# The last pair's list entries by one-hot products instead of scatters, lists and tile table kept on chip

## What was changed

The scatters into `slots` now cover seven pairs. For the last pair, each entry's place is split into a row (place modulo 128) and a column (expert and tile), both made into one-hot matrices; 24 products of 128x128 add up to the last pair's entries, 4 columns for each expert. VectorE makes all row one-hots and a third of the column one-hots between the steps of the tile table, ScalarE the other columns by Abs and Relu. `slots` is read into the room of a weight tile (`win_sb`, which now stays allocated), where the last pair's columns are merged with the part of the stored lists that shares a tile with them. The counts come from a product with the last pair's marks instead of GpSimd's sums. The tile table is still stored and read back, now within the layer's block, and the experts' block reads both from the chip. Of the pair before the last, four of its scatters move behind GpSimd's power for `rstd`.

```diff
-                    cuts = (0, 5, 12, 16, 3 * TOPK) if pairs(n) else (8, 11, 13, 21, 3 * TOPK)
+                    cuts = (0, 5, 12, 16, 3 * TOPK) if pairs(n) else (8, 11, 13, 17, 3 * TOPK)
...
-                    if listed_early(r):
+                    if r == PAIRS - 2:
                         list_places(r)
                         count_marks(r)
                         fill_lists(r, 0, 3 * TOPK)
...
+                for n in range(2):
+                    sp.wait_ge(scat[n], (PAIRS - n) // 2 * 3 * TOPK * 16)
+                sp.dma_start(lists[:, 0:SLOT_COLS], a["slots"].rearrange("(p c) o -> p (c o)", p=P)).then_inc(lists_in, 16)
                 sp.wait_ge(ready, 1)
...
                 sp.wait_ge(table_out, 16 * FIELDS)
+                sp.dma_start(tile_tab, a["tab"].rearrange("(o q) t -> o q t", o=1)).then_inc(tab_back, 16)
+                sp.wait_ge(tab_back, 16)
+                sp.wait_ge(merged, 1)
...
+                act.wait_ge(slot_done, PAIRS)
+                for j in range(1, 3):
+                    for q in range(TOPK):
+                        own.mark(nc.scalar.activation(apart[:, (j - 1) * TOPK + q], iota_p, ACT.Abs, bias=base[:, j, q:q + 1], scale=-1.0))
+                    own.wait()
+                    nc.scalar.activation(col_hot[:, j * TOPK:(j + 1) * TOPK], apart[:, (j - 1) * TOPK:j * TOPK], ACT.Relu,
+                                         bias=row_no[:], scale=row_neg[:]).then_inc(cols_act, 1)
...
-                pe.wait_ge(macc_done, PAIRS)
-                mm(counts, ones_b[:], macc[:], start=True, stop=True).then_inc(counted, 1)
+                mm(counts, ones_b[:], macc[:], start=True, stop=False)
+                for j in range(3):
+                    last = mm(counts, ones_b[:], mk[:, j], start=False, stop=j == 2)
+                last.then_inc(counted, 1)
+                for j in range(3):
+                    pe.wait_ge(hots_done, 2 * (j + 1))
+                    if j:
+                        pe.wait_ge(cols_act, j)
+                    for q in range(TOPK):
+                        last = mm(q_list[:, j], row_hot[:, j * TOPK + q], col_hot[:, j * TOPK + q], start=q == 0, stop=q == TOPK - 1)
+                last.then_inc(list_pe, 1)
...
+                def list_window():
+                    dve.wait_ge(consts, 3)
+                    own.step(v.tensor_scalar(row_no[:], tokf[:, 0:1], 1.0 - (PAIRS - 1) * 2.0 * SEQ, None, ALU.add))
...
+                    dve.wait_ge(before_pe, 1)
+                    own.step(v.tensor_copy(tile0i, counts_before))
...
+                def late_places():
...
+                    own.step(v.scalar_tensor_tensor(base[:], topf[:], float(LATE), hif[:], ALU.mult, ALU.add))
+                    v.tensor_tensor(base[:], base[:], on[:], ALU.add).then_inc(slot_done, 1)
...
+                def late_hots(u):
+
+                    j, q = (0, u) if u < TOPK + 2 else ((u - 4) // 2 - 2, (u - 4) % 2 + TOPK)
+                    if q < TOPK:
+                        v.tensor_scalar(col_hot[:, j * TOPK + q], iota_p, base[:, j, q:q + 1], row_no[:], ALU.is_equal, ALU.mult)
+                    else:
+                        r0 = j * TOPK + (q - TOPK) * (TOPK // 2)
+                        v.tensor_tensor(row_hot[:, r0:r0 + TOPK // 2], iota_p.unsqueeze(1).to_broadcast([P, TOPK // 2, P]),
+                                        posk[:, j, r0 - j * TOPK:r0 - j * TOPK + TOPK // 2].unsqueeze(2).to_broadcast([P, TOPK // 2, P]),
+                                        ALU.is_equal).then_inc(hots_done, 1)
+
+                def merge_lists():
+                    dve.wait_ge(list_pe, 1)
...
+                    dve.wait_ge(lists_in, 16)
...
+                    v.tensor_tensor(lists[:, SLOT_COLS:LIST_COLS], fresh, prior, ALU.add).then_inc(merged, 1)
...
+                    def step(ins):
+                        nonlocal hots
+                        done = own.mark(ins)
+                        if hots < TOPK + 6:
+                            late_hots(hots)
+                            hots += 1
+                        own.wait(done)
...
                 tile_table()
+                merge_lists()
...
-                sp.dma_start(tab[:], a["tab"].rearrange("(o q) t -> o q t", o=1)).then_inc(tab_in, 16)
-                sp.dma_start(slots[:], a["slots"].rearrange("(p c) o -> p (c o)", p=P)).then_inc(slots_in, 16)
```

More of the change, by code:

```diff
@@ L700 @@
 SLOT_COLS = E * EXP_TILES + 1
+LATE = 4
+LIST_COLS = SLOT_COLS + E * LATE
+assert E * LATE == P
 PAIRS = BATCH // 2
@@ L933, in ring_order, with build_layer @@
     return order
-def build_layer(nc, win, macc, head, thr, iters, a):
+def build_layer(nc, win, macc, head, thr, iters, lists, tile_tab, a):
     with ExitStack() as ctx:
@@ L1002, in build_layer @@
         fi = s.sb("fi", [P, FIELDS, 2], I32)
+        row_no = s.sb("row_no", [P, 1])
+        dummyf = s.sb("dummyf", [P, 1])
+        row_neg = s.sb("row_neg", [P, 1])
+        late_off = s.sb("late_off", [P, 3])
+        ts = s.sb("ts", [P, 2])
+        late = s.sb("late", [P, 2])
         words = prod[:, 0:8 * E].rearrange("p (k e) -> p k e", e=E)
@@ L1007, in build_layer @@
         ef, cs, neg, oppf, itf = (sm[:, 0:2], mx[:, 0:2], topf[:, 0, 0:2], topf[:, 1, 0:2], topf[0:1, 2, 0:1])
+        m1f = m1[:].rearrange("p h t -> p (h t)")
+        iota_p = m1f[:, 0:P]
+        tile0, tile0i = m1f[:, P:P + E + 1], m1f[:, 2 * P:2 * P + E].bitcast(I32)
+        step0, rank0 = m1f[:, 2 * P + E:2 * P + 2 * E], m1f[:, 2 * P + 2 * E:2 * P + 3 * E]
+        relp = m1f[:, 3 * P:3 * P + 3 * E].rearrange("p (j e) -> p j e", j=3)
+        m0b = m0[:, 0].rearrange("p h t -> p (h t)").bitcast(BF16)
+        row_hot = m0b[:, 0:3 * TOPK * P].rearrange("p (q c) -> p q c", c=P)
+        col_hot = m0b[:, 3 * TOPK * P:6 * TOPK * P].rearrange("p (q c) -> p q c", c=P)
+        m0f = m0[:, 1].rearrange("p h t -> p (h t)")
+        held = m0f[:, 0:E * EXP_TILES].rearrange("p (e t) -> p e t", t=EXP_TILES)
+        kept = m0f[:, E * EXP_TILES:2 * E * EXP_TILES].rearrange("p (e t) -> p e t", t=EXP_TILES)
+        added = m0f[:, 2 * E * EXP_TILES:2 * E * EXP_TILES + 3 * P].rearrange("p (j c) -> p j c", c=P)
+        fresh = m0f[:, 2 * E * EXP_TILES + 3 * P:2 * E * EXP_TILES + 4 * P]
+        prior = m0f[:, 2 * E * EXP_TILES + 4 * P:2 * E * EXP_TILES + 5 * P]
+        apart = zs[:].rearrange("p m b t -> p (m b t)")[:, 0:2 * TOPK * P].rearrange("p (q c) -> p q c", c=P)
         xtail = x2t[:].rearrange("p j k t -> p (j k t)").rearrange("p (m b t) -> p m b t", m=MI, b=2)
@@ L1020, in build_layer @@
         counts = ps_g[:, 0:E]
+        counts_before = ps_g[:, E:2 * E]
         ss_cols = ps_g[:, 2 * SEQ + S1:2 * SEQ + S1 + N_BLK]
         q_sim = ps_q[:, 0:3 * P].rearrange("p (j e) -> p j e", j=3)
+        q_list = ps_q[:, 0:3 * P].rearrange("p (j c) -> p j c", j=3)
         q_lg = ps_q[:, 3 * P:3 * P + 3 * E].rearrange("p (j e) -> p j e", j=3)
@@ L1081, in build_layer @@
         counted = s.sem("counted")
+        before_pe = s.sem("before_pe")
+        hots_done = s.sem("hots_done")
+        cols_act = s.sem("cols_act")
+        list_pe = s.sem("list_pe")
+        lists_in = s.sem("lists_in")
+        tab_back = s.sem("tab_back")
+        merged = s.sem("merged")
         ready = s.sem("ready")
@@ L1248, in _ @@
                         gate_y(i, 1)
+                        nc.gpsimd.iota(iota_p, pattern=[[1, P]], base=0, channel_multiplier=0,
+                                       allow_small_or_imprecise_dtypes=True).then_inc(consts, 1)
                     if pairs(n + 1):
@@ L1275, in _ @@
                 for n in range(2):
-                    pool.wait_ge(scat[n], PAIRS // 2 * 3 * TOPK * 16)
+                    pool.wait_ge(scat[n], (PAIRS - n) // 2 * 3 * TOPK * 16)
             @block.scalar
@@ L1573, in _ @@
                         if k == 4 and pairs(r):
+                            if r == PAIRS - 1:
+                                pe.wait_ge(macc_done, PAIRS - 1)
+                                mm(counts_before, ones_b[:], macc[:], start=True, stop=True).then_inc(before_pe, 1)
                             one_hots(r)
@@ L1803, in router_places @@
                     v.tensor_scalar(tokf[:], tokf[:], float(2 * SEQ), None, ALU.add).then_inc(slot_done, 1)
-                def tile_table():
-                    dve.wait_ge(counted, 1)
[L1807 to L1813, removed]
-                                             gf[:].unsqueeze(2).to_broadcast([P, 2, E]), ALU.is_le))
[L1815 to L1845, removed]
@@ new lines, in list_window @@
+                def list_window():
+                    dve.wait_ge(consts, 3)
+                    own.step(v.tensor_scalar(row_no[:], tokf[:, 0:1], 1.0 - (PAIRS - 1) * 2.0 * SEQ, None, ALU.add))
+                    own.step(v.tensor_scalar(dummyf[:], gf[:, 0:1], TOKENS + 1.0, None, ALU.add))
+                    own.mark(v.tensor_scalar(row_neg[:], row_no[:], -1.0, None, ALU.mult))
+                    for j in range(3):
```

(121 more changed lines are left out.)

## What the kernel has to compute

```python
x = hidden_states.reshape(-1, H)                        # 3072 tokens x 512
router_probs = softmax(x @ gate_weight.T)               # 32 experts
router_top_value, router_indices = top_k(router_probs, 8)
...
new_sec = jnp.where(best_sim < 0.5, sec, best_primary)  # the last 4 choices may move to one of the first 4
rerouted = jnp.concatenate([prim, new_sec], axis=1)
combine = jnp.sum(one_hot(rerouted, 32) * routing_weights[..., None], axis=1)
for e in range(32):                                     # expert_step
    g, u = split(x @ wgu[e].T); y += (silu(g) * u) @ wd[e].T * combine[:, e:e+1]
```

## Baseline

| | |
|---|---|
| time before, median of 3 runs | 1622.94 us (1618.2 to 1624.97) |
| the profiled execution: time, span | 1618.8 us, 1617.1 us |
| PE busy | 1432.0 us (89%) |
| GpSimd busy | 928.4 us (57%) |
| VectorE busy | 942.8 us (58%) |
| ScalarE busy | 708.1 us (44%) |
| PE busy, 922 to 958 us | 9.17 of 36.00 us |
| PE busy, 967 to 990 us | 0.00 of 23.00 us |
| GpSimd busy, 967 to 990 us | 16.61 of 23.00 us |

### Its profile

One profiled execution on the slowest core, in us unless ns is written; L12 is line 12 of the kernel. 1 busy time (PEld: TensorE's weight loads), 2 busy tenths in 40 slices (PEclk: granted clock), 3 DMA queues, 4 the chain that ended last, 5 costly groups with the idle time before them and its releaser, 6 DMA issues. The chain is left out here.

```text
span 1617.1 us, 41622 instructions
## 1 busy us (share of the span) xinstructions
PE 1432.0 (89%) x13935; PEld 1006.8 (62%) x13936; DVE 942.8 (58%) x2574; ACT 708.1 (44%) x1640; POOL 928.4 (57%) x1095
## 2 busy tenths in 40 slices
PE   7899999767999999999998602999999999999997
PEld 6888888355685766857664401656566666665664
DVE  6776876256679798798985450434334434333443
ACT  3544444065867758587681100333333333333332
POOL 6777876012231778787777674555555545554554
PEclk9999999876999999999995755999999999999998
DMA  6021000161453543535321103777777777776765
GB/s 225 22 75 37 10 17 4 61 231 63 114 149 103 168 130 94 150 103 168 108 48 40 41 2 122 163 193 161 173 171 164 186 174 165 172 186 159 175 118 93
DMA packets 104146, 191.67 MB, mean 119 GB/s; under 512 B 38647, under 2 KB 58399, under 8 KB 99280
## 3 DMA queue, kind: packets, MB, share of 16 engines
q0 software_dynamic: 36992, 88.26, 25.8%
q1 hardware_dynamic: 67024, 101.61, 20.9%
HBM read 139.97 MB, written 49.84 MB: 117 GB/s over the span
## 5 line engine op out<-in xcount | busy, mean ns | idle before, releaser
L2000 POOL DMA_INDIRECT out_h<-moe_yy,moe_idx_s x121 | 190.8, 1577 | 251.9 <-DVE moe_idx_s L2062 90.3
L2142 PE MATMUL moe_ps_gu<-moe_wgu,moe_xt 128*128 x960 | 331.8, 489 | 0.0
L1226 POOL DMA_INDIRECT scratch_slots<-lay_toki,lay_slot x192 | 217.5, 1133 | 57.3 <-issue 57.3
L2142 PEld LDWEIGHTS moe_ps_gu<-moe_wgu,moe_xt 128*128 128x128 f32 x960 | 173.6, 191 | 96.5 <-issue 1.1
L2039 ACT ACTIVATE moe_sl<-moe_ps_gu 128x192 f32<-128x192 f32 x120 | 39.6, 330 | 363.2 <-PE moe_ps_gu L2142 363.2
L1502 PE MATMUL lay_ring<-head_wout,lay_yb 128*128 128x512 f32 x384 | 171.7, 601 | 3.5 <-POOL lay_yb L1198 3.4
L1643 DVE SCALAR_TENSOR_TENSOR lay_xa<-lay_ring,head_cw,lay_xa 128x378 f32<-128x378 f32 (+5 forms) x240 | 133.2, 604 | 69.5 <-ACT lay_xa L1289 67.6
L437 PE MATMUL tok_ps<-tok_w 64*64 64x128 f32 (+6 forms) x2304 | 153.9, 283 | 11.4 <-issue 3.8
L1418 PE MATMUL lay_ring<-lay_xnt,win_sb 128*128 128x128 f32 (+2 forms) x1152 | 162.0, 286 | 0.9 <-ACT lay_xnt L1321 0.7
L1994 POOL DMA_INDIRECT moe_xg<-scratch_xg,moe_idx_g x123 | 130.7, 1062 | 48.6 <-issue 25.9
L590 DVE COPY tok_w<-tok_ps 64x256 f32<-64x256 f32 x320 | 135.1, 422 | 35.0 <-PE tok_ps L449 20.8
(11 more groups left out here) (309 smaller groups left out, 2819.3 us busy)
## 6 DMA issues: line engine op xcount, KB each, us to landing
lay_m<-scratch_cum SPq DMA_DIRECT2D x16, 1536.0 KB, 8.8
moe_wgu<-in_wgu SPq DMA_DIRECT2D x32, 768.0 KB
moe_wd<-in_wd SPq DMA_DIRECT2D x32, 384.0 KB
out_h<-lay_hres SPq DMA_DIRECT2D x48, 128.0 KB
scratch_xg<-lay_x SPq DMA_DIRECT2D x48, 128.0 KB
win_sb<-in_win SPq DMA_DIRECT2D x1, 4384.0 KB, 17.3
lay_m<-scratch_cum SPq DMA_DIRECT2D x16, 256.0 KB, 12.2
scratch_slots<-lay_toki,lay_slot POOLq DMA_INDIRECT x192
```

The lines of the kernel that those rows point to most:

```text
L1226: pool.indirect_dma_start(out=a["slots"], out_offset=bass.IndirectOffsetOnAxis(ap=slot[i % 2][:, j, k:k + 1], axis=0), in_=toki[i % 2][:, ...
L2000: pool.indirect_dma_start(out=a["out"], out_offset=bass.IndirectOffsetOnAxis(ap=idx_s[n][:, 0:1], axis=0), in_=yy[n][:], in_offset=None, b ...
L2142: last = mm(ps_gu[b][:], xt[b][:, t], wgu[:, bass.ds(r * KD + t, 1)].rearrange("p o n -> p (o n)"), start=t == 0, stop=t == KD - 1)
```

## A guess before measuring

The last pair's 24 scatters were taken to bound the stretch, then VectorE's table and its way through memory. Experts' block 13 us earlier plus some 2.7 us of lists' load made about 16 us: 1607 us, range 1600 to 1614.

## On the chip

Run time went down by 1.4%.

The changed kernel takes 1599.12 us (median of 4 runs, 1591.8 to 1603.71); the kernel before, with one run more, 1620.84 us (median of 4, 1618.2 to 1624.97). The ratio is 0.986, 95% interval 0.9813 to 0.9906: some 15 to 30 us less, 21.7 us by the medians. The range of 1600 to 1614 us missed the median by 0.9 us on the low side; two of the four runs lie in it.

What follows compares the result with a forecast made beforehand.

Steps and rivals of the forecast that it cites:

- the 24 scatters of the last pair: GpSimd issues them from 958.41 to 987.82 us, one per 1.28 us, holding back the expert stage; the change removes them.
- what would end the stretch next: VectorE's tile table, ready near 962.5 us, and its way through memory; experts' block near 977.5 instead of 990.4 us.
- The list window would cost 1.5 us: VectorE's list window, some 15 small operations and one of 768 columns: about 4.6 us against an idle 3.08 us.
- The table with 14 one-hots would take 15 us: VectorE's tile table: 34 steps (8.2 us) become 41, with 14 one-hots between them, about 10 + 5 us.
- The table's store would land 12.1 us after the table was ready, the read back cost 3 us: SyncE's store: 2.4 us of issuing and 9.7 us of waiting, giving 974.6; reading back about 3 us more.
- The load of the lists out of the experts' block would be worth 2.7 us: In the experts' block: the load of the lists, of which some 2.7 us counted, is gone.
- The slow case of the prediction: One-hots and steps three times the estimate, table's store and return twice: experts start 5 us later, 1628 us; slower 0.03.
- The router 4.7 us earlier: Four scatters move behind GpSimd's rstd power, which can begin up to 4 x 1.28 us earlier; last router starts 4.7 us earlier.
- The products, ScalarE's columns and the merge would hide: Before the experts' block: these end near 966.5 us and hide, the block starting near 977.5 us.
- Nothing would change in the expert loop: In the expert loop after the experts' block begins: nothing changes.

## Review

### Why the prediction was right in its main cause and too small in its size

**The main cause is the 24 scatters of the last pair, which stood at the end of the layer's block.** With them taken out and replaced by products on PE, the kernel takes 1599.1 instead of 1620.8 us; with 24 such scatters put back behind the rest into a list that nothing reads, all else of the change kept, it took 1615.7 us, and the stretch from GpSimd's power for the row sums to the experts' block, 83.9 us before and 66.7 us after, was 84.5 us. The prediction named this cause, and also what would end the stretch next: VectorE's tile table and its way through device memory. The traces show the way through memory at the end. What started it in the changed kernel was not the table, though, but something that the prediction did not name: SyncE stores the table only behind its wait for the scatters of the other seven pairs, and these landed at 955.65 us. The table was ready at 955.76 us, while SyncE was still busy with the lists' load that follows the scatters, so it did not hold the store. The two are level within 0.2 us, which is luck; a faster table alone would have gained nothing more. With the router's start put back (below) the table came 3.9 us later, and then it set the end.

**The step that failed is the sum of what VectorE and the table's way would give back: its terms were put too long, VectorE's list window and tile table above all (3.2 of 4.8 us).** The prediction let the stretch shrink by 13 us and the first gather come 16 us earlier; by the traces it shrank by 17.2 us, and the gather came 20.5 us earlier after the same mark. Term by term:

- *The list window would cost 1.5 us.* It was put at 4.6 us against 3.08 us of idle time. It took 2.6 us (924.26 to 926.88 us) and cost nothing, as 0.54 us of the idle time were left: several of its operations don't wait for one another, and three small ones in a row took 0.26 us together.
- *The table with 14 one-hots would take 15 us*: 10 for its 41 steps, at the 0.24 us that each of the 34 steps had taken before, and 5 for the one-hots. It took 13.3 us (942.41 to 955.76 us). The six one-hots of 512 columns did last 0.68 us each, but a one-hot and its step together came every 0.67 to 0.73 us and not every 0.92 us, as the step's own wait passed under the one-hot; that is most of the 1.7 us. The eight of 128 columns last 0.32 to 0.55 us; with them between, the steps came every 0.34 to 0.48 us, the same steps before every 0.22 to 0.47 us, so each added about 0.1 us, which is what the 5 us had left for them. The 27 steps without a one-hot took 6.0 us, 0.22 us each.
- *The table's store would land 12.1 us after the table was ready, the read back cost 3 us.* It was 11.3 us (955.76 to some 967.05 us), 0.2 us of it the scatters' and the lists' load's, and 2.8 us to the new block. Store and return are thus 14 us, beside no other large transfer than the load of the lists, which had landed by 958.75 us. The 2.8 us are 1.9 for the read back and 0.9 to the block's first instruction; the prediction had taken its 3 us from another transfer, the load of the lists, so that this term fits is partly luck.
- *The load of the lists out of the experts' block would be worth 2.7 us.* It was 3.3 us: the rest of the gain at the gather (20.5 - 17.2).

Together these make 1.5 + 1.7 + 0.8 + 0.2 + 0.6 = 4.8 us, what lies between the predicted 13 + 2.7 = 15.7 us (rounded to 16) and the 20.5 us. A further 2.1 us of the 7.9 us between 1607 and 1599.1 us are the base: 16 us were subtracted from a median of 1622.94 us, which became 1620.84 us with a fourth run. The rest, 1.2 us (21.7 us by the medians against 20.5 us in the traces), is less than the runs of one kernel differ by (1591.8 to 1603.7 us).

The slow case of the prediction does not add up either: VectorE at three times 15 us and the store and return at twice 15 us would start the experts some 32 us later than before, not 5 us. Nothing of the kind was seen.

**The router 4.7 us earlier: right.** Four scatters of the pair two before the last, moved behind GpSimd's power for `rstd`, let it begin 6.4 instead of 11.1 us after the power for the row sums. With that part undone in the changed kernel, the stretch was 3.6 us longer (70.3 us) and the kernel took 1605.3 us (four runs that hardly overlap those of the changed kernel); with that part alone in the kernel before, the time was 1624.2 us, ratio 1.0019 (0.9995 to 1.0042). So it counts only once the scatters are gone, and belongs to the gain only as the second half of the change.

**The products, ScalarE's columns and the merge would hide: right.** ScalarE's columns were done at 949.7 us, PE's products at 950.9 us, the merge at 961.0 us; the table was back on the chip only at about 969.0 us.

**Nothing would change in the expert loop: as far as the traces go, right.** From the first gather to the end it was 629.4 us in the profiled execution of the changed kernel, 627.6 us with the earlier power undone and 633.2 us with the 24 scatters put back; it was 620.7 us in the kernel before and 630.9 us there with the earlier power alone. In one trace of each it swings by some 12 us with no order by kernel, so a change of a few us would not be seen. That is why the two profiled spans, 1617.1 and 1602.0 us, are only 15.1 us apart, less than the medians.

**Left open.** The power for the row sums comes at 903.2, 901.0 and 901.9 us in the three kernels with the lists on chip, at 906.4 and 905.0 us in the two without. Nothing ahead of it was meant to change; whether these 2 to 5 us belong to the change or to the executions, no run here tells. (With the scatters put back, the first of the eight such powers came already 5.5 us earlier than in the kernel before, at 421.3 instead of 426.8 us, and the time from the first to the last was the same, 479.7 against 479.6 us.) The kernel with the scatters put back is also some 2 us faster than its stretch explains.

### What to carry to other kernels

When work that ends a stage is removed, look for what ended just under it, and price that with the transfers that were hidden so far: here some 30 us of scatters (24, one per 1.28 us) were taken away and 17.2 us of the stretch came back, the earlier router included, since the table's way through memory, hidden before, now ends it. A shift that brings one engine forward was worth nothing while another held the end (1624.2 us with the earlier power alone), and was worth 3.6 us of the stretch once that one was gone. And independent operations put between dependent small steps cost less than their own length (here some 0.1 us of 0.33, and some 0.5 us of 0.68), so the sum of lengths was too high.

### What was not expected of the hardware

Storing the 5 KB of the tile table from 128 partitions, in five transfers of 1 KB of single words, took 8.5 us from issue to landing (median; 10.3 us in the kernel before, beside the scatters); reading the same 5 KB back in one transfer to one partition took 1.9 us (issue at 967.10 us, 0.26 us, then 1.6 us of waiting). The Trainium skill, "DMA: Bandwidth & Descriptors", section "Anatomy of one DMA", puts a fixed cost of about 2.0 us on a DMA, fitted on GpSimd's path; the read back by SyncE agrees with that, the store does not come near it. Its section "Specifications" asks for 512 bytes or more in a transfer for full rate, and the store's pieces of one word are far below; that this is what makes it slow was not run. The packets in the trace speak against the moving of the words as the main part: in the changed kernel with the earlier power undone, where the lists' load was out of the way, the store was issued from 958.39 us on, its 1360 packets lay between 959.1 and 961.6 us, and SyncE went on at 969.35 us. Between 961.6 and 969.3 us the trace has no packet at all; what fills these 7.7 us no run here tells.

GpSimd's scatters lengthened single steps of VectorE. In the changed kernel's table the three steps that began 0.53 or 0.54 us after a scatter had begun (951.53, 952.79 and 954.08 us) took 0.42 to 0.44 us; the same three steps took 0.17 us where no scatter ran beside them, 0.78 us less together. With the 24 scatters put back, the same three steps were long again, 0.52 to 0.54 us after a scatter began.

After the pause PE began the experts' products at half its clock, which it had had ahead of the pause too (0.50 from 947 to 951 us). Granted clock in the changed kernel by stretch (us, busy us of PE, PEld, DVE, ACT and POOL with counts, granted clock as a share, DMA share, GB/s):

```profile
947.00:951.00 4.00, 3.10 (x24) 2.31 (x24) 3.79 (x16) 2.71 (x7) 3.08 (x4) 0.50 0.01 0
951.00:976.00 25.00, 0.00 (x0) 0.00 (x0) 9.28 (x34) 0.00 (x0) 6.14 (x8) 0.50 0.27 77
976.00:979.00 3.00, 2.04 (x7) 1.53 (x8) 0.55 (x3) 1.67 (x2) 0.82 (x2) 0.50 0.95 310
979.00:982.00 3.00, 3.00 (x6) 1.63 (x5) 0.19 (x1) 0.20 (x1) 0.57 (x1) 0.50 0.94 340
982.00:984.00 2.00, 2.00 (x5) 0.98 (x5) 0.00 (x0) 0.12 (x1) 0.00 (x0) 0.50 0.45 104
984.00:988.00 4.00, 4.00 (x20) 2.56 (x19) 1.94 (x6) 1.20 (x3) 0.37 (x1) 1.00 0.62 250
```

The share of 0.50 is 1.2 GHz, 1.00 is 2.4 GHz. PE had been idle from 951 to 976 us, and the clock rose only near 984 us, so that the first expert tile's eight products took 5.33 us, those of the next tile 2.75 us. In the kernel before, the idle time was longer (958 to 1000 us), but the clock rose within the first tile, whose products took 3.86 us. This went neither by the pause nor by the kernel: in the kernel before with the earlier power alone, after as long a pause, they took 5.28 us, and in the changed kernel with that part undone, after as short a pause as here, 3.98 us. So no trace shows that the shorter pause saved anything of the clock.
